# Context stage of a two-layer gated cross-attention kernel: a new order of turned x rows, weight loads, weight scaling and statistics

### Which function is being tuned?

```python
x = x + tanh(g_xattn[0]) * (fake_quant(layernorm(x)) @ fake_quant(ctx))      # a
x = x + tanh(g_ffn[0]) * (quant_per_token(layernorm(x)) @ W.T + bias)        # b, W = W_int * block scale
k, v = ctx @ Wk, ctx @ Wv                                                     # for the attention of layer 1
x = x + tanh(g_xattn[1]) * attention(layernorm(x) @ Wq, k, v) @ Wo
x = x + tanh(g_ffn[1]) * (layernorm(x) @ W4.T)
```

### What does the change do?

On SyncE's queue, for chunks 0 and 1 the next weight load (`after_wd(2c)`) is issued ahead of the second turned tile instead of behind it; in chunk 2 it stands ahead of the first. The turned rows 0 and 1 of x leave the end of chunk 1 and stand in chunk 2 behind its second turned tile; rows 2 and 3 leave the end of chunk 2 and stand behind `after_wd(6)`. On VectorE the scaling of the even weight tile moves: in chunk 2 ahead of `k_low` and the third turned tile's low half, in chunk 1 behind `ctx_round(u + 2)`. In the last chunk the statistics of the third pair of rows go ahead of `wd_low(T - 2)`, and `ln1_affine` ahead of `wd_scale(T - 1)`. The work itself stays.

```diff
                 if c > 0:
                     store_k(c - 1)
+                if c == 2:
+                    after_wd(2 * c)
                 ctx_turn(u + 1)
                 if u + TB < U:
                     load_ctx(u + TB)
+                if c < 2:
+                    after_wd(2 * c)
                 ctx_turn(u + 2)
-                after_wd(2 * c)
                 if c == 0:
                     load_ctx(u + TB + 1)
+                if c == 2:
+                    xt1(0)
+                    xt1(1)
                 store_v(c)
                 ctx_turn(u + 3)
...
                 load_x(c)
-                if c > 0:
-                    xt1(2 * c - 2)
-                    xt1(2 * c - 1)
...
             load_x(NCH - 1)
             store_k(NCH - 2)
             after_wd(6)
+            xt1(2)
+            xt1(3)
             store_v(NCH - 1)
...
                 stats(2 * c - 2, 2 * c - 2)
+                if c == 2:
+                    wd_scale(2 * c + 2)
                 k_low(c, 0)
                 wd_low(2 * c + 1)
                 ctx_low(u + 3)
                 stats(2 * c - 1, 2 * c - 1).then_inc(s["ln1_stat"], 1)
                 d()
                 ln1_affine(c - 1)
-                wd_scale(2 * c + 2)
                 ctx_round(u + 2)
+                if c == 1:
+                    wd_scale(2 * c + 2)
                 ln1_round(2 * c - 2)
...
             c = NCH - 1
+            ln1_stats(c - 1)
             wd_low(T - 2)
+            ln1_affine(c - 1)
             wd_scale(T - 1)
-            ln1_stats(c - 1)
-            ln1_affine(c - 1)
             ln1_round(T - 4)
```

### Where does the old version spend its time?

One profiled execution on the slowest core, in us unless ns is written; L12 is line 12 of the kernel. 1 busy time (PEld: TensorE's weight loads), 2 busy tenths in 40 slices (PEclk: granted clock), 3 DMA queues, 4 the chain that ended last, 5 costly groups with the idle time before them and its releaser, 6 DMA issues.

```text
span 835.5 us, 14036 instructions
## 1 busy us (share of the span) xinstructions
PE 818.1 (98%) x4498; PEld 331.7 (40%) x4498; DVE 583.2 (70%) x855; ACT 449.5 (54%) x743; POOL 537.8 (64%) x235
## 2 busy tenths in 40 slices
PE   9999899999999999999999999999999999999998
PEld 8666644444444432222222222222222223444443
DVE  6887669887478677888878888878888601355632
ACT  5435476565421257777767777777777774012210
POOL 6745239967343347988889888889888889122310
PEclk9999999999999999999999999999999999999999
DMA  7999974428995216545455455365455353122351
GB/s 258 253 268 277 242 179 118 114 51 181 255 225 139 64 60 137 111 102 111 98 123 124 98 107 123 91 135 123 98 109 118 61 101 64 38 51 50 63 164 75
DMA packets 120822, 107.81 MB, mean 129 GB/s; under 512 B 85324, under 2 KB 105804, under 8 KB 116684
## 3 DMA queue, kind: packets, MB, share of 16 engines
q1 hardware_dynamic: 115120, 71.59, 33.6%
q0 software_dynamic: 4608, 33.56, 19.9%
q10 hardware_dynamic: 1052, 2.10, 0.8%
HBM read 41.55 MB, written 12.58 MB: 65 GB/s over the span
## 4 chain that ended last, share of the span: by engine, by line
PE 56%; DMA 15%; POOL 15%; issue 5%; DVE 4%; ACT 2%; DVEq 1%; SPq 1%; POOLq 0%; ACTq 0%
POOL wraw L613 12%; DMA tail<-wraw 10%; PE sbank L1728 9%; PE mpair L1638 5%; PE sbank L1698 5%; PE sbank L1709 5%; PE sbank L1497 4%; PE sbank L1499 4%; PE sbank L1498 4%; PE sbank L1809 3%; PE sbank L1811 3%; DMA regD<-wraw 3%; PE mpair L1622 2%; PE mpair L1623 2%; DMA regC<-X 2%
## 5 line engine op out<-in xcount | busy, mean ns | idle before, releaser
L1357 DVE TENSOR_REDUCE mx<-mpair 128x1 f32<-128x1024 f32 x256 | 302.2, 1217 | 60.2 <-PE mpair L1638 59.3
L918 ACT ACTIVATE regC<-sbank 128x512 f32<-128x512 f32 x512 | 277.9, 594 | 107.9 <-PE sbank L1698 105.3
L1698 PE MATMUL sbank<-regD 98*128 98x512 f16 x512 | 176.7, 384 | 0.8 <-ACT regC L918 0.7
L613 POOL TENSOR_TENSOR wraw<-regC 128x2048 f32<-128x2048 f32 x32 | 148.7, 4648 | 33.1 <-DMA tail<-wraw 28.3
L1638 PE MATMUL mpair<-regD 96*128 96x512 f16 x512 | 155.9, 380 | 1.1 <-DVE mx L1357 0.4
L1709 PE MATMUL sbank<-regC,regD 128*32 128x512 f32 x1024 | 136.4, 605 | 0.1
L1698 PEld LDWEIGHTS sbank<-regD 98*128 98x128 f16 x512 | 49.0, 97 | 176.4 <-ACT regC L918 136.8
L613 POOL TENSOR_TENSOR regD<-regC 128x2048 f32<-128x2048 f32 x16 | 76.5, 4782 | 14.0 <-ACT regC L918 14.0
L613 POOL TENSOR_TENSOR tail<-regC 128x2048 f32<-128x2048 f32 x16 | 76.8, 4799 | 0.0
L1638 PEld LDWEIGHTS mpair<-regD 96*128 96x128 f16 x512 | 47.6, 98 | 54.4 <-DVE mx L1357 13.9
L1728 PE MATMUL sbank<-regR,xT_hi 128*128 128x512 f16 x224 | 66.7, 379 | 0.0
(11 more groups left out here) (196 smaller groups left out, 1247.9 us busy)
## 6 DMA issues: line engine op xcount, KB each, us to landing
regD<-wraw POOLq DMA_DIRECT2D x16, 1024.0 KB, 7.0
tail<-wraw POOLq DMA_DIRECT2D x16, 1024.0 KB, 7.0
xT_lo<-in_ctx SPq DMA_DIRECT2D x16, 512.0 KB, 4.5
wraw<-in_L_ffn_W_int SPq DMA_DIRECT2D x8, 512.0 KB, 4.4
X<-in_x SPq DMA_DIRECT2D x4, 1024.0 KB, 6.8
wraw<-in_L_xattn_Wq SPq DMA_DIRECT2D x8, 512.0 KB, 3.7
wraw<-in_L_xattn_Wo SPq DMA_DIRECT2D x8, 512.0 KB, 4.4
regD<-q_hi_scratch SPq DMA_DIRECT2D x32, 128.0 KB, 2.5
```

Source lines behind the costliest of these rows:

```text
L613: nc.gpsimd.tensor_tensor(p_sum[pr if pr < 3 else 1][:, :, :], probs[:, (2 * pr) % 4, :, :], probs[:, (2 * pr) % 4 + 1, :, :], ALU.add).th ...
L918: nc.scalar.activation(probs[:, kt % 4, h, :], bank[4 + h % 2], ACT.Exp, scale=SCALE).then_inc(s["exp_ok"], 1)
L1357: v.tensor_reduce(mx[m][:, bass.ds(n, 1)] if par is not None else mx[m][:, n:n + 1], slot[:, :, :], AX.XY, ALU.max).then_inc(s["mx_red"], 1)
L1698: pe.matmul(bank[4 + h % 2], kst[par][0:98, kt * P:(kt + 1) * P], qst[par][0:98, h * 512:(h + 1) * 512], start=True, stop=True).then_inc(s ...
```

### What were the times without the change?

| | |
|---|---|
| time, median of 3 runs | 835.21 us (834.28 to 835.68) |
| the profiled execution | 837.32 us, span 835.5 us |
| TensorE (PE) busy | 818.1 us, 98% of the span |
| VectorE (DVE), ScalarE (ACT), GpSimd (POOL) busy | 583.2, 449.5, 537.8 us |
| granted TensorE clock, mean | 0.998 of full speed |

### What happened to the run time?

New time over old: 0.9964, so close to no change.

| | before | after |
|---|---|---|
| median of 22 runs each | 835.99 us | 833.09 us (829.24 to 835.71) |
| ratio after to before | | 0.9964, 95% interval 0.9953 to 0.9975 |
| profiled execution | 837.32 us, span 835.5 us | 833.76 us, span 831.9 us |

The kernel became faster by 0.36%, which is 3.0 us; the two medians lie 2.9 us apart, and 4.4 us were forecast. One of the 22 runs of the kernel before took 1628.79 us, and without it the median is 835.83 us. The profiled execution of before was a long one for its kernel (837.32 us against a median of 835.99), so the 3.6 us between the two spans overstate the change a little. The kernel before was run again beside each group of experiments, with medians of 834.49 and 835.28 us; kernels of different groups are therefore compared by their ratios to it.

What follows compares the result with a forecast made beforehand. TensorE, busy for 98% of the span, was taken as the bound. Gains of 3.2 + 1.7 + 1.3 = 6.2 us, less 1.5 to 2 us of new waiting, gave a forecast of 830.8 us, range 828.3 to 834.6.

Steps and rivals of the forecast that it cites:

- The main cause: Context stage: turned x rows held SyncE's queue, delaying context turns, a low half and weight tile 6's scaling; 3.2 us wait.
- the 1.3 us wait: Chunk 1: TensorE waits at a weight turn for a low half VectorE writes behind other work; 1.3 us should go.
- Two rows of x hold the queue for 6.1 us: SyncE's queue, context stage: the two x rows, now ahead of the last context turn, hold it some 1.9 + 4.2 us.
- 1.5 to 2 us of new waiting at the last tile: Context stage: given back because the last context tile's turn stands behind two x rows while TensorE wants it earlier.
- forecast 6.2 us: Context stage, sum of gains: 3.2 us weight tile 6 wait, 1.7 us clock, 1.3 us chunk 1 wait.
- The 1.7 us of clock: After the weight tile 6 wait: clock at 0.64 then 0.93 for 4 us each; 1.7 us should go with the wait.
- The shift should be passed on to the end: Behind the context stage: TensorE is bound by itself, waits under 1 us each, so the gain reaches the end.
- The strongest way to the slower side: Last turn 4 to 5 us late, clock falls again (1.7 us), statistics and weight 7 late: 836.5 us; slower 0.07.

### Why was the prediction right in direction and too large in size?

The forecast was 830.8 us, 4.4 us less than 835.2; measured was a ratio of 0.9964 (interval 0.9953 to 0.9975), a gain of 3.0 us (833.09 against 835.99 us in the medians), inside the range.

**The main cause was named rightly.** Two turned rows of x stood on SyncE's queue ahead of the context turns of chunk 2; the low half of the last context tile, which needs a buffer that a turn must free, came late on VectorE, and the scaling of weight tile 6 stood behind it, at 90.99 us, while TensorE stood still for 3.2 us. With nothing but the rows of x moved, the kernel took 833.15 against 835.28 us, ratio 0.9969 (0.9957 to 0.9980), and the wait for the weight tile shrank to 0.6 us: that is the whole gain, within the intervals. It is not the clock alone: with VectorE's order put back and only the queue changed, the 8 of 12 runs with a mean clock of 0.999 or more had a median of 831.42 us, against 834.14 us in such runs of the kernel before beside them. VectorE's new order added nothing that can be measured (0.9971 without it). The loads and the scaling in the early chunks alone gave 0.9987 and took the 1.3 us wait away, as forecast. Whether the two gains add up cannot be told from intervals of about 0.1% each way.

**"Two rows of x hold the queue for 6.1 us" was read as a price of these rows; it is a price of the place.** After the change the rows took 1.34 us each, and the turn of tile 13, now in their place behind the same loads, held the queue for 5.33 and 3.28 us. So the last tile came no earlier: its high half was issued at 88.83 us, against 87.51 before, while TensorE, free of its earlier waits, was ready for it at 91.7 us and got it at 95.05 us.

**The term "1.5 to 2 us of new waiting at the last tile" was too small**, and with the clock below it is the step that set the size. TensorE waited 3.4 us in the profiled run, as long as it had before for the weight tile. With the last turn ahead of the rows of x the wait was gone. Of the forecast 6.2 us, 3.4 and 1.7 us were thus given back there, and the profiled stage ended only 0.7 us earlier than before; with VectorE's last chunk put back to the old order, where the wait was 2.6 us and the clock held, it ended 4.2 us earlier.

**The 1.7 us of clock were counted as gone, and came back in half of the runs.** In the profiled run the granted clock was 0.59 for 4 us behind the new wait, against 0.64 behind the old one. Of 22 runs 11 had a mean clock under 0.999 and a median of 833.93 us, 11 had 0.999 or more and a median of 831.43 us. With the wait filled by 40 idle products, and the tile as late as ever, all 6 runs kept the clock, the stage ended 1.8 us earlier than in the profiled kernel after, and the kernel took 831.44 against 835.28 us, ratio 0.9953. That is not clear of the 0.9964 of the change. In 29 runs of the kernel before, those under 0.999 were only 0.5 us slower in the median than the others, so what a fall costs by the end is left open between that and 2.5 us. The Trainium skill, page "TensorE: Matmul & The Clock Gate", section "What's actually happening", has two states of the clock, 2.4 and 1.2 GHz, with the throttled one as the default that activity releases; the trace agrees on two rates: products of 256 columns started 0.11 us apart ahead of the wait and for 0.9 us behind it, then 0.21 us apart.

**"The shift should be passed on to the end" failed past a point.** The reason given, waits under 1 us each behind the stage, was also slightly off: one for the transfer of folded probabilities was 1.1 us in the kernel before. With the last context turn moved ahead of the rows of x the stage ended 4.8 us earlier than in the profiled kernel after, but the ratio was 0.9972, no better than the 0.9964 of the change. In the profiles 3.0 us of that lead were lost in three steps of 1.0 us each: up to block a, with a wait of 0.9 us for the copy of the column sums, which stands on ScalarE behind the last rows of x; up to the first score, with waits for VectorE's updates of x of 1.5 against 0.8 us; and in the attention, with waits for transfers of folded probabilities of 2.4 against 1.4 us. The strongest way to the slower side, a last turn 4 to 5 us late with the clock down, came true for the most part (3.4 us and the fall), but did not eat the whole gain.

**What stays open.** In the profiled pair only 0.7 us of the 3.6 came in the stage; 1.5 us came in the attention, which the change does not touch. Its length from first score to first output product was 402.1 to 404.3 us over the eight kernels that were profiled, and the waits for the transfers of folded probabilities were 1.1 to 3.0 us, shortest and longest in the same kernels (with the wait filled: 402.1 and 1.1; before: 404.3 and 3.0). Whether the time at which the attention starts sets these waits, or chance does, one profile of each cannot say.

### What carries over to other kernels?

Before a wait is counted as won, look for the next thing that TensorE needs, and when it lands: here a scaled weight and a turned tile stood a few microseconds apart, and reordering moved the wait from one to the other. A long issue on a DMA queue belongs to what was queued ahead of it, so moving the held instruction moves the hold on to its successor. Where the clock falls behind a wait, compare many runs by their mean clock. Filling the wait is worth a try beside removing it: here 40 idle products gave 0.9953 and the earlier turn 0.9972, with intervals that overlap.

### What did the runs show of the hardware that was not expected?

- In the kernel after, the same DMA transpose of one tile held SyncE's queue for 1.23 to 6.48 us. The longest came behind loads: the one at 45.96 us took 6.48 us behind loads of a weight tile, two context tiles and 1 MB of x and the stores of k, the one at 73.08 us 5.33 us behind the same kinds of transfers, and the next but one, at 81.83 us, 1.25 us.
- In single profiles the clock fell behind waits of TensorE of 3.2, 3.3 and 3.4 us and not behind 2.4 and 2.6 us. By its mean clock, one and the same kernel did it in 11 of 22 runs, and the kernel before in 20 of 29. The Trainium skill, page "TensorE: Matmul & The Clock Gate", section "What's actually happening", calls the number of slow products at the start of a kernel run-variable; here, far behind the start, it is whether the clock falls at all that varied from run to run.
- One clip of 128x1024 float16 numbers on VectorE, ahead of block b, took 2.30 us before, beside a subtraction on GpSimd that reads float32, and 0.43 us with the x rows alone moved, where it began 0.28 us before that subtraction. In the timeline of the kernel before the two rows end within 0.3 us of each other:

```profile
131.02 2.30 DVE L1259 TENSOR_SCALAR r<-r 128x1024 f16<-128x1024 f16 x1
```

```profile
130.91 2.13 POOL L528 TENSOR_TENSOR regC<-wraw,regC 128x1024 f16<-128x1024 f32 x1
```

With the x rows alone moved:

```profile
129.12 0.43 DVE L1261 TENSOR_SCALAR r<-r 128x1024 f16<-128x1024 f16 x1
```

In the kernel after the clip took 1.34 us. It stands in the chain that ended last in both kernels, before and after, and the 0.96 us by which it is shorter are nearly all of the 1.0 us that the kernel after gained between the end of the stage and block b. Nothing in the change aims at it. With the clip at 0.43 us the way from block a to block b was 17.2 us, against 17.3 us with 1.34 us, so beyond that something else sets the pace.
